# Window attention over 1024 tokens: the transposes of the probabilities issued ahead of the scores in each step, and their read-out on VectorE ahead of the bias addition

**Profile.** One profiled execution on the slowest core, in us unless ns is written; L12 is line 12 of the kernel. 1 busy time (PEld: TensorE's weight loads), 2 busy tenths in 40 slices (PEclk: granted clock), 3 DMA queues, 4 the chain that ended last, 5 costly groups with the idle time before them and its releaser, 6 DMA issues. The chain is left out here.

```text
span 4967.2 us, 119647 instructions
## 1 busy us (share of the span) xinstructions
PE 4657.7 (94%) x45598; PEld 3042.2 (61%) x45598; DVE 4104.5 (83%) x6648; ACT 3936.1 (79%) x6776; POOL 1214.1 (24%) x870
## 2 busy tenths in 40 slices
PE   2899999997999999999999999999999999999953
PEld 1677777764666666666666666666666666666632
DVE  5788888884888888888888888888888888888833
ACT  0677777775888888888888888888888888888844
POOL 0455555551111111211211121121111112112100
PEclk7899999998999999999999999999999999999977
DMA  6566666652122122222212222221221222122168
GB/s 235 133 160 164 167 161 160 161 135 62 44 52 57 47 49 58 52 48 53 59 46 50 57 50 47 58 56 47 53 57 46 50 57 53 47 56 59 33 264 366
DMA packets 479376, 448.06 MB, mean 90 GB/s; under 512 B 280672, under 2 KB 398944, under 8 KB 476128
## 3 DMA queue, kind: packets, MB, share of 16 engines
q1 hardware_dynamic: 461408, 386.40, 30.0%
q10 hardware_dynamic: 16400, 28.38, 1.5%
q0 software_dynamic: 1008, 25.69, 1.2%
HBM read 156.83 MB, written 77.87 MB: 47 GB/s over the span
## 5 line engine op out<-in xcount | busy, mean ns | idle before, releaser
L1117 DVE CUSTOM_DVE_ANT_0 g_score<-g_s_ps,gbias 128x1024 f32<-128x1024 f32 x1568 | 1914.9, 1221 | 473.3 <-PE g_s_ps L989 445.0
L1073 ACT ACTIVATE g_probs<-g_score,row_min 128x1024 f32<-128x1024 f32 x1568 | 1802.9, 1150 | 385.8 <-DVE row_min L1117 366.7
L973 PEld LDWEIGHTS g_t_ps<-ident,g_probs 128*128 128x128 f32 x12544 | 1449.9, 141 | 392.9 <-issue 64.9
L973 PE MATMUL g_t_ps<-ident,g_probs 128*128 128x128 f32 x12544 | 1649.5, 274 | 20.9 <-DVE g_probs_t L1127 13.7
L1127 DVE COPY g_probs_t<-g_t_ps 128x512 f32<-128x512 f32 x1568 | 1075.8, 686 | 2.8 <-PE g_t_ps L973 2.8
L1064 ACT ACTIVATE g_probs_t<-g_t_ps 128x512 f32<-128x512 f32 x1568 | 926.0, 591 | 118.0 <-PE g_t_ps L973 113.9
L989 PE MATMUL g_s_ps<-g_kstack,g_qstack 128*128 128x512 f16 x3136 | 942.4, 382 | 13.9 <-DMA g_qstack<-g_ql 13.3
L1016 PE MATMUL g_o_ps<-g_probs_t,g_vals 128*32 128x256 f32 x12544 | 839.2, 385 | 0.9 <-DVE g_probs_t L1127 0.9
L989 PEld LDWEIGHTS g_s_ps<-g_kstack,g_qstack 128*128 128x128 f16 x3136 | 243.2, 98 | 668.3 <-issue 372.5
L1180 POOL TENSOR_SCALAR fin<-g_y,out_b_g 128x512 f32<-128x512 f32 x98 | 153.4, 1566 | 1934.4 <-issue 1632.1
L1016 PEld LDWEIGHTS g_o_ps<-g_probs_t,g_vals 128*32 128x32 f32 x12544 | 327.5, 109 | 268.4 <-issue 132.6
(11 more groups left out here) (136 smaller groups left out, 5653.0 us busy)
## 6 DMA issues: line engine op xcount, KB each, us to landing
stack<-parts SPq DMA_DIRECT2D x1024, 98.0 KB, 2.7
chunk<-in_x SPq DMA_DIRECT2D x49, 512.0 KB, 8.3
strip<-in_x SPq DMA_DIRECT2D x32, 784.0 KB, 7.5
net<-done_strip SPq DMA_DIRECT2D x32, 784.0 KB, 4.4
tokens<-net SPq DMA_DIRECT2D x196, 128.0 KB, 3.0
g_kstack<-g_kh SPq DMA_DIRECT2D x392, 64.0 KB, 2.0
g_kstack<-g_kl SPq DMA_DIRECT2D x392, 64.0 KB, 2.0
g_qstack<-g_qh SPq DMA_DIRECT2D x392, 64.0 KB, 2.0
```

The source lines that it names most:

```text
L973: mm = t.transpose(t_ps[:, k, m * P:(m + 1) * P], probs[:, b, at:at + P], c["ident"][:, :])
L1073: a.activation(probs[:, b, :], score[:, b, :], ACT.Exp, bias=row_min[:, b:b + 1], scale=-1.0, accum_out=row_sum[:, p, s:s + 1]).then_inc(e ...
L1117: v_.tensor_tensor_reduce(score[:, b, :], s_ps[:, b, :], c["gbias"][:, h, at:at + GW, :].rearrange("p r c -> p (r c)"), 1.0, 3.0e38, ALU.a ...
```

**Timings so far.**

| | us |
|---|---|
| median of 3 runs (4971.27 to 4973.85) | 4972.52 |
| the profiled execution's own time | 4968.78 |
| its span | 4967.2 |
| first and last transpose of the 1024-token stage (L973), from the span's start | 1180.3 and 4743.6 |
| TensorE busy (matmuls) | 4657.7 (94%) |
| VectorE busy | 4104.5 (83%) |
| ScalarE busy | 3936.1 (79%) |
| GpSimd busy | 1214.1 (24%) |

**Task.**

```python
qkv = (x @ qkv_w.T).reshape(B, N, 3, NUM_HEAD, hd).transpose(2, 0, 3, 1, 4)
q, k, v = (qkv[0], qkv[1], qkv[2])
attn = jnp.einsum('bhnd,bhmd->bhnm', q, k) * hd ** 0.5
bias = rel_table[rel_idx.reshape(-1)].reshape(N, N, NUM_HEAD).transpose(2, 0, 1)
attn = jax.nn.softmax(attn + bias[None], axis=-1)
out = jnp.einsum('bhnm,bhmd->bhnd', attn, v).transpose(0, 2, 1, 3).reshape(B, N, D)
return out @ proj_w.T + proj_b
```

**Change tried.** In each step of the 1024-token stage TensorE issues the transposes of unit s-2 before the scores of unit s instead of behind them, and VectorE reads out half 1 of unit s-2 before the bias addition of unit s instead of behind it. Every wait and every instruction stays; ScalarE's order stays too.

```diff
@@ TensorE, body of step s @@
                 for s in range(UNITS):
                     b = s % 2
+                    v, u = (w, s - 2) if s >= 2 else (w - 1, s - 2 + UNITS)
+                    if there(v, NWIN):
+                        turn_half(v, u, 0, b)
+                    if there(v, NWIN):
+                        turn_half(v, u, 1, b)
                     if there(w, NWIN):
 
                         if s == 0:
@@ -989,11 +994,6 @@
                             mm = t.matmul(s_ps[:, b, k * 512:(k + 1) * 512], qstack[p][:, h, qt * P:(qt + 1) * P],
                                           kstack[p][:, h, k * 512:(k + 1) * 512], start=True, stop=True)
                         mm.then_inc(scored, 1)
-                    v, u = (w, s - 2) if s >= 2 else (w - 1, s - 2 + UNITS)
-                    if there(v, NWIN):
-                        turn_half(v, u, 0, b)
-                    if there(v, NWIN):
-                        turn_half(v, u, 1, b)
                     for n, kind, half, at in turns_at(w, s):
                         product(w, p, n, kind, half, at)
@@ VectorE, body of step s @@
                 for s in range(UNITS):
                     b = s % 2
+                    v, u = (w, s - 2) if s >= 2 else (w - 1, s - 2 + UNITS)
+                    if there(v, NWIN):
+                        n = v * UNITS + u
+                        g, qi, h = u // GROUP, (u // NH) % QG, u % NH
+                        v_.wait_ge(turned, 2 * n + 2)
+                        if u % GROUP == 0 and positive(v * GPW + g - 1):
+                            v_.wait_ge(group_done, v * GPW + g - 1)
+                        v_.tensor_copy(probs_t[g % 2][:, h, 4:8, qi * P:(qi + 1) * P],
+                                       t_ps[:, 1, :].rearrange("p (k q) -> p k q", k=4)).then_inc(pt_copied[1], 1)
                     if there(w, NWIN):
...
                         v_.tensor_tensor_reduce(score[:, b, :], s_ps[:, b, :],
                                                 c["gbias"][:, h, at:at + GW, :].rearrange("p r c -> p (r c)"),
                                                 1.0, 3.0e38, ALU.add, ALU.min, row_min[:, b:b + 1]).then_inc(biased, 1)
-                    v, u = (w, s - 2) if s >= 2 else (w - 1, s - 2 + UNITS)
-                    if there(v, NWIN):
-                        n = v * UNITS + u
-                        g, qi, h = u // GROUP, (u // NH) % QG, u % NH
-                        v_.wait_ge(turned, 2 * n + 2)
-                        if u % GROUP == 0 and positive(v * GPW + g - 1):
-                            v_.wait_ge(group_done, v * GPW + g - 1)
-                        v_.tensor_copy(probs_t[g % 2][:, h, 4:8, qi * P:(qi + 1) * P],
-                                       t_ps[:, 1, :].rearrange("p (k q) -> p k q", k=4)).then_inc(pt_copied[1], 1)
-
```

**Predicted.** TensorE bounds the stage before, a two-step loop after: 4.69 us plus hand-overs 0.35 plus product banks 0.38 gives 5.42 a pair, x 784 = 4249 us instead of 3563, 686 more, a little taken off: 5640 us, range 5340 to 5860.

**Outcome.** Run time went up by 10.8%.

The changed kernel took 5507.3 us, median of four runs (5505.77 to 5510.72), against 4971.9 us before: a ratio of 1.1078 with a 95% interval of 1.1064 to 1.1092, slower by 535 us. It lies inside the range forecast (5340 to 5860) and 133 us under the likeliest value, 5640.

What follows compares the result with a forecast made beforehand.

Steps and rivals of the forecast that it cites:

- TensorE as the limit before: 1024-token stage's attention steps: TensorE busy 995.29 of 1000 us at full clock; a pair of steps takes 4.54 us.
- Before, the loop spans three steps: Old order: scores of step s need nothing younger than transposes of s-3, so transposes to transposes spans three steps.
- Members of the ring: New two-step loop: transposes 1.04, VectorE read-out 0.69, bias addition 1.22, exp 1.15, ScalarE's read-out 0.59; 4.69 us.
- Hand-overs: Waits between the new loop's members, estimated at 0.35 us for all, making 5.04 us a pair.
- ScalarE's product banks: Ten bank reads per 16-pair window, odd steps, between exp and read-out: about 6 us a window, 0.38 a pair.
- TensorE idle a sixth: After the change, in the 1024-token stage, TensorE idles a sixth of the time.
- A lower clock: Idle gaps may lower the granted clock and lengthen TensorE's part of the loop; no size given.

**Why the prediction came out right, and the term that was too large.**

The forecast was a slower kernel, 5640 us, because the new order lets each unit wait for a younger one: a loop (below called a ring) from transposes back to transposes would close in two steps instead of three and take 5.42 us for a pair of steps where TensorE's work takes 4.54.

**Main cause.** VectorE's read-out of unit s-2 ahead of the bias addition of s joins transposes, read-out, bias addition, exp, ScalarE's read-out of the unit between, and the next transposes but one, in a ring of two steps. The chain is closed by each engine's order as much as by the semaphores. It measures 4.84 us, and 5.23 on average with what ScalarE reads in between, against 4.54 us a pair before, when TensorE was busy 995 of 1000 us. Over 784 pairs that is the 536 us by which the stage grew. Two halves of the change run apart, and two ways to shorten the ring, show it:

- With VectorE's new order alone and TensorE's old one, the kernel took 5510.87 us, the whole loss. With TensorE's new order alone it took 6361.91 us, because then a ring of 3.15 us closes in every step. So the two parts do not add up: once VectorE's order is changed, TensorE's costs nothing that a single run shows, and TensorE's alone is much worse than both.
- With ScalarE's reads of the product bank moved ahead of the exp the changed kernel took 5270.0 us; with the transposes beginning with the half that does not need ScalarE's read-out, 5165.37; with both, 5051.24. The work stayed the same in all three. The first confirms the price of the reads, the second that ScalarE's read-out is a member. With both the ring is no longer the limit in most turns: TensorE is (986 of 1000 us busy), and a turn of matmuls without a gap takes 4.63 us in this order.
- The second does not confirm VectorE's read-out as a member. There the bias addition waited 363.5 us for its scores (30.9 with the whole change), so what is left over is another ring, through the scores that stand behind the transposes.

**TensorE as the limit before: right.** 3563 us for 784 pairs, 4.54 us each, no slack; any ring longer than that shows in full.

**Before, the loop spans three steps: true of that loop, which is not the only one.** With the same two rearrangements in the kernel before, the time went from 4974.38 to 5142.23 us where none was expected: there a ring of two steps (scores, bias addition, VectorE's read-out, transposes, values, scores) takes 4.76 us. In the kernel before I estimate it at 4.32 (the half that needs the read-out starts 0.44 us later there), only 0.22 under TensorE's 4.54. The forecast did not count it; that it lay under TensorE's work was luck.

**Members of the ring: right.** The sum of durations was 1.04 + 0.69 + 1.22 + 1.15 + 0.59 = 4.69 us. ScalarE's read-out, which is of another unit and stands in the ring only by ScalarE's order and the transposes' bank, is in it: transposes waited 490.9 us for it after, 1.1 before. The Trainium skill (Perfetto Trace Analysis, Optimizing Tensor Performance, Matmuls) advises to rotate independent matmul groups through different PSUM banks so that reading one overlaps the next; the 490.9 us are such a wait, as here each half of every unit comes back to the same bank. That more banks would take it away no run here shows.

**Hand-overs: too large.** I added 0.35 us for them and got 5.04 us; the ring measures 4.84, so they are worth 0.15. An instruction's recorded duration is not what it adds to a ring: the bias addition began 0.61 us after the start of a read-out recorded at 0.69, and this gain pays for part of the hand-overs elsewhere (exp 1.26 us after the start of a bias addition of 1.22, transposes 0.72 after that of a read-out of 0.58). The 0.2 us a pair make 157 us over 784 pairs; the forecast missed by 133, as it had already taken 18 off its sum.

**ScalarE's product banks: right.** 0.38 us a pair forecast; 8 x 0.49 + 2 x 1.24 = 6.4 us a window, 0.40 a pair, measured. They stand in odd steps, and the even steps wait with them, since each engine takes the steps in turn.

**TensorE idle a sixth: somewhat too much.** It was busy 880 of 1000 us, so it idled an eighth.

**A lower clock: did not happen.** The granted clock stayed at 1.00 in the stage.

**What to carry to other kernels.**

For a software pipeline over several engines, write down the order of each engine and follow every ring: each wait, and each "stands behind" in an engine's own queue. The time of a step is at least the ring's length divided by the steps that it spans, so a move in one queue that takes a ring from three steps to two (here 4.84 us over two, 2.42, against 2.27 of work) costs time though no engine is full. Where such an order is wanted, put instructions that are not in the ring into its waits (a bank read ahead of an exp gave 237 us), and let first run what does not need the late member (342 us); but follow the rings again after every move, as the same two edits cost 168 us in the old order.

**What the runs showed of the hardware.**

With TensorE's order changed alone the engine was busy 789.64 of 1000 us, with a wait in nearly every step, and the granted clock still stayed at 1.00 (2.4 GHz) in that stretch. In the last stage of the kernel before, with 35.21 of 100 us busy and pauses of up to 19.47 us, it was 0.71 on average, between the two levels (1.2 and 2.4 GHz). The prediction had allowed for a lower clock through idle gaps; with a fifth of idle time in pieces of at most 1.3 us there was none.
